# Row scatters to expert slots, each held until a step of the shared experts' products

### Which function is being tuned?

```python
scores = sigmoid(xf @ gate_w.T)
topv, topi = top_k(scores, 2)
topv = topv / topv.sum(-1)
y = mlp(xf, sw1, sw2, sw3)              # shared experts, all tokens
for e in range(16):                     # routed experts
    y = y + mlp(xf, w1[e], w2[e], w3[e]) * dw[:, e]   # dw: topv at topi, else 0
x = x + gb * y                          # mlp: (silu(x w1) * (x w3)) w2
```

### What was edited?

Each scatter gets a wait of its own ahead of it. With j = 16k + t the scatter's number (0 to 31), g = j // 8 and q = j % 8, the first four of each eight wait for the four down products of group g, one each. The other four wait for an up product: up 6 (`su_p` at 7) for all four in g = 0, up 7 and up 8 for two each in g = 1, up 10 and up 11 for two each in g = 2, and up 11 for all four in g = 3.

```diff
             for k in range(TOPK):
                 gp.wait_ge(pos_s, k + 1)
                 for t in range(TT):
+
+                    g, q = divmod(k * TT + t, 2 * GT)
+                    if q < GT:
+                        gp.wait_ge(sy_p, GT * g + q + 1)
+                    else:
+                        gp.wait_ge(su_p, (7, 8, 11, 12)[g] + ((q - GT) // 2 if g in (1, 2) else 0))
                     place_rows(k, t)
```

### Where does the old version spend its time?

How to read it: one execution, slowest core, us unless ns; L and a number is a source line. 1 busy time by engine, 2 the same in 40 slices (tenths; PEclk the granted TensorE clock), 3 DMA queues, 4 the chain that set the end, 5 groups by cost and what they waited for, 6 DMA issues and landing times.

```text
span 482.5 us, 11919 instructions
## 1 busy us (share of the span) xinstructions
PE 396.6 (82%) x4946; PEld 288.6 (60%) x4946; DVE 243.0 (50%) x471; ACT 122.4 (25%) x265; POOL 140.1 (29%) x138
## 2 busy tenths in 40 slices
PE   1818989999999898987859989869999999999000
PEld 0416868787878686866424656546777777776000
DVE  4515676757676676657463658532222222221093
ACT  1101213121313131302104320403333333343140
POOL 9000011110202020202200478712344334434262
PEclk9968999999999999999779999979999999999555
DMA  8983332724242415080200134232233332320582
GB/s 294 307 206 79 109 81 78 241 71 122 64 128 61 129 47 143 26 225 28 67 2 0 55 110 174 87 98 78 80 91 92 92 96 86 103 89 10 152 292 79
DMA packets 53323, 52.72 MB, mean 109 GB/s; under 512 B 22148, under 2 KB 48301, under 8 KB 52662
## 3 DMA queue, kind: packets, MB, share of 16 engines
q1 hardware_dynamic: 41024, 28.94, 21.8%
q0 software_dynamic: 4576, 12.40, 8.0%
q10 hardware_dynamic: 7670, 10.62, 6.5%
HBM read 28.88 MB, written 21.05 MB: 103 GB/s over the span
## 4 chain that ended last, share of the span: by engine, by line
PE 69%; DVE 9%; POOL 8%; issue 5%; DMA 5%; SPq 1%; ACT 1%; POOLq 0%; ACTq 0%; DVEq 0%
PE bank L1204 13%; PE bank L1219 8%; POOL hslots L435 7%; PE bank L1039 7%; PE bank L1012 7%; PE bank L974 6%; PE bank L1120 4%; PE bank L1027 3%; PE bank L1021 3%; PE bank L1056 3%; PE bank L991 3%; PE bank L1188 2%; PE bank L1212 2%; PE bank L1004 2%; DVE region L934 2%
## 5 line engine op out<-in xcount | busy, mean ns | idle before, releaser
L449 POOL DMA_INDIRECT yrows<-second_region,sloti x48 | 47.2, 984 | 86.8 <-ACT second_region L594 86.0
L1204 PE MATMUL bank<-region,second_region 128*128 x192 | 67.8, 478 | 0.5 <-DVE second_region L908 0.4
L908 DVE COPY second_region<-bank 128x256 f32<-128x256 f32 x48 | 20.4, 425 | 88.7 <-PE bank L1188 88.7
L1219 PE MATMUL bank<-w,second_region 88*128 x192 | 49.6, 380 | 1.1 <-ACT second_region L589 1.1
L435 POOL DMA_INDIRECT hslots<-hx,posi x32 | 36.6, 1143 | 38.9 <-DVE posi L815 29.4
L1120 PE MATMUL bank<-xT_region,sw 128*128 128x512 f32 (+1 forms) x96 | 46.4, 639 | 0.6 <-DVE second_region L701 0.6
L1204 PEld LDWEIGHTS bank<-region,second_region 128*128 128x128 f32 x192 | 33.8, 196 | 14.3 <-issue 4.5
L1012 PE MATMUL bank<-region,second_region 64*32 64x128 f32 x1024 | 37.4, 277 | 5.9 <-issue 5.9
L692 DVE RECIPROCAL second_region<-bank 128x256 f32<-128x256 f32 x16 | 28.1, 1758 | 23.4 <-PE bank L1044 23.4
L409 POOL TENSOR_TENSOR rstd2s<-ve,cft 128x2 f32<-128x2 f32 x8 | 5.5, 691 | 118.4 <-DVE ve L715 118.4
L1012 PEld LDWEIGHTS bank<-region,second_region 64*32 64x32 f32 x1024 | 26.9, 108 | 16.0 <-issue 15.9
(11 more groups left out here) (142 smaller groups left out, 605.5 us busy)
## 6 DMA issues: line engine op xcount, KB each, us to landing
hslots<-zeros ACTq DMA_DIRECT2D x8, 768.0 KB, 4.0
second_region<-hslots SPq DMA_DIRECT2D x48, 128.0 KB, 2.0
region<-vd SPq DMA_DIRECT2D x32, 128.0 KB, 3.0
region<-yrows SPq DMA_DIRECT2D x16, 256.0 KB, 5.3
modb<-moddram SPq DMA_DIRECT2D x8, 384.0 KB, 4.0
w<-w2T POOLq DMA_DIRECT2D x4, 704.0 KB, 15.8
region<-second_region SPq DMA_DIRECT2D x64, 32.0 KB, 1.9
vd<-second_region SPq DMA_DIRECT2D x8, 256.0 KB, 2.2
```

What stands on the lines that cost most here:

```text
L449: gp.indirect_dma_start(yrows, bass.IndirectOffsetOnAxis(ap=sloti[:, s:s + 1], axis=0), yo[:, s % RING, :], None, bounds_check=TOPK * T - ...
L908: dve.tensor_copy(rT[:, s % 2].rearrange("p c t -> p (c t)"), RTP).then_inc(rT_s, 1)
L1204: last = pe.matmul(UP(s), rT[:, s % 2, c, :], w13[:, c, bass.ds(experts[s], 1), :], start=c == 0, stop=c == C - 1)
L1219: last = pe.matmul(YP(s), hT2[0:IH, s % 2, k, :], w2[:, k, bass.ds(experts[s], 1), :], start=k == 0, stop=k == 1)
```

### How fast was the old version?

| what | value |
|---|---|
| time, median of 3 | 482.65 us (482.62 to 485.91) |
| the profiled execution: time, span | 484.36 us, 482.5 us |
| TensorE (PE) busy, share of span | 396.6 us, 82% |
| VectorE (DVE) busy | 243.0 us, 50% |
| ScalarE (ACT) busy | 122.4 us, 25% |
| GpSimd (POOL) busy | 140.1 us, 29% |
| the 32 scatters to `hslots` (L435), busy, mean | 36.6 us, 1143 ns |
| their share of the chain that ended last | 7% |

### What was predicted before the run?

The prediction took POOL's row of scatters, then landing and fetch, to bound the start of tile 0, with TensorE nearly balanced. The later last scatter gave a sum of +6.7 us and a time of 489.4 us, range 487.7 to 491.4.

### What happened to the run time?

The edit cost 1.3% of the run time.

The changed kernel took 490.86 us, the median of ten executions (488.88 to 498.3). Ten executions of the kernel before, the three known ones among them, have a median of 485.56 us (481.4 to 490.36). The medians lie 5.3 us apart; the ratio of 1.0132, with a 95% interval from 1.0082 to 1.0182, compares the means of the executions outside the chip's slower state, 490.95 and 484.56 us: slower by 1.3%, some 6.4 us. Three more executions of the changed kernel are on record, with 491.47, 493.04 and 498.12 us.

The account below looks back on a forecast made before the run.

Parts of the forecast that it names:

- The last eight scatters set the delay: Row's end on POOL: scatter 27 waits for the last down product, four follow; scatter 31 starts 6.3 to 7.1 us later.
- The issue after a wait: Ahead of scatter 27 on POOL: 0.81 us of issue time after its release, so it more likely starts at 316.7 us.
- The earlier waits cost nothing: Scatters before the last eight, on POOL: their waits add nothing, since the products they wait for come in time.
- TensorE takes nothing from the spacing: Shared products on TensorE: they run on without waiting for POOL, so spreading the scatters takes nothing from them.
- The rival: Scatters had held back one-hots or operands; spreading ends shared products 3 us earlier, about 486 us; no separate chance given.
- A low clock may add a little after the longer idle time: After TensorE's longer idle time: a low clock may add a little; no size given.

### Why was the prediction right in its main step and wrong in another?

The kernel became slower because tile 0 of the routed experts can't be fetched before the last of the 32 scatters has landed, and the change holds POOL back in a row of scatters that had no slack. In the kernel before the scatters followed each other from the moment their positions were known; the last landed at 317.11 us, 1.2 us after the last shared product, so the routed tiles already waited for it. With the waits TensorE stood idle for 9.91 us ahead of tile 0 where it was 3.40, and 6.5 us is the whole loss at this place; the measured ratio of 1.0132 is 6.4 us on the mean of 484.56. With the same 32 waits set on products that are long done, so that none holds, the ratio was 1.0025 (0.9984 to 1.0066): it is the holding that costs, not the instructions.

- **The last eight scatters set the delay, 6.3 to 7.1 us: right.** The last shared down product releases the 28th scatter, and four more follow at 1.27 us. With the waits of the last eight alone TensorE's idle time was 9.89 us, the same as with all of them. That all 32 follow each other at 1.27 us, as the prediction read it, is not so: five were busy for 1.17 to 3.06 us instead of 0.96, but none of the last five.
- **The issue after a wait: too large.** The prediction took 0.81 us between a release and the scatter, from the first scatter's wait for its positions. Between TensorE's last product and the scatter it released the chain of waits shows 0.27 us, so the delay is 6.5 and not 7.1.
- **"The earlier waits cost nothing, since their products come in time": wrong.** This is the step that failed: it put the waits of the first 24 scatters at nothing, and no row that it used shows when their products end. They don't come in time, since POOL would have been ready earlier: it lost 2.0 us at the first scatter, 1.5 at the fifth and 1.1 at the twenty-first. The trace of the kernel before had it already. The up product that the fifth scatter was made to wait for ends there at 278.10 us, and that scatter started at 274.91. With the waits of the first eight scatters alone tile 0 came 3.9 us later (ratio 1.0114), with those of the first 24 alone 5.1 us later (1.0124). That nothing was missing in the sum is luck in this step: the last eight waits are later still and hide the others. The costs of the waits taken alone, 5.1 us for the first 24 and 6.5 for the last eight, don't add; the latest release together with the scatters behind it counts. A reader who took the last eight waits away on the strength of that sentence would have kept 5.1 of the 6.5 us.
- **TensorE takes nothing from the spacing: right.** `sitters` and the last down group took 6.8 us before and after, at a granted clock of 1.00 in both. The rival, by which spreading the scatters would let the products end 3 us earlier, finds nothing in the trace: from the up product that runs as the scatters begin to the last down group it is 44.67 us before and 44.66 after.
- **A low clock may add a little after the longer idle time: not shown.** The tiles begin near the lower level of the clock (1.2 of 2.4 GHz) in both kernels, with a granted clock of 0.52 and 0.50 over their first 6.7 us. Up to the third tile's transposes they took 6.70 us in the kernel before and 6.90 in the changed one, but 6.54 with the waits of the last eight alone, behind the same pause as in the changed kernel (9.89 us).
- **The time, 489.4 us forecast and 490.86 measured: the starting level was off.** It was taken from three executions, 482.65 us. Ten executions of the same kernel have a median of 485.56, and 25 others 483.67, from 481.23 to 487.25. That the forecast came within 1.5 us is in part luck: the level was 2.9 us too low, and the two medians lie only 5.3 us apart where 6.7 was forecast. The step itself measured 6.5 us in the trace, and the forecast rise of 1.4% lies within the measured interval of 0.8 to 1.8%.

### What carries over to other kernels?

Before a stream of transfers is spread out, look at what waits for its last one: a row of 32 scatters whose last landing is what the next stage already waits for has no room for a pause anywhere, and a pause at the first scatter counts as much as one near the end. For each wait, reckon its release plus all the work still behind it on that engine, and take the latest; a wait that looks harmless may only be hidden behind a later one. A difference of 1% is read from a distance within the trace, here from one product to tile 0, rather than from the whole time, which varied by more than 1% without any change.

### What did the runs show of the hardware that had not been expected?

VectorE's comparisons hold POOL's scatters. In the changed kernel the one-hot comparisons and the scatters beside them read so, in VectorE's timeline:

```profile
297.07 2.29 DVE L837 TENSOR_TENSOR xT_region<-cft,posf 128x2048 bf16<-128x2048 f32 x1
...
299.88 2.28 DVE L837 TENSOR_TENSOR xT_region<-cft,posf 128x2048 bf16<-128x2048 f32 x1
```

and in POOL's:

```profile
297.13 3.07 POOL L435 DMA_INDIRECT hslots<-hx,posi  x1 [0.30 <-issue]
300.51 2.49 POOL L435 DMA_INDIRECT hslots<-hx,posi  x1 [0.30 <-issue]
303.31 0.96 POOL L435 DMA_INDIRECT hslots<-hx,posi  x1 [0.31 <-PE bank L1136]
```

A scatter that takes 0.96 us alone took 3.07 and 2.49 beside comparisons with both inputs in SBUF, while these kept their 2.29 and 2.28 us. Each of the two ended 0.84 us after its comparison. The kernel before shows the same sizes for two other scatters, the 17th and 18th where here it is the 14th and 15th, so it goes with the comparisons, and the change neither removed nor made it. The Trainium skill, "SBUF — State Buffer", section "Who interferes with whom", says that such an instruction of VectorE contends with GpSimd's reads of SBUF. The rows agree that POOL is held; that the reads are what it is held at, no run here shows.

The granted clock behind one and the same pause differed between executions. Ahead of `sitters` TensorE idles for 1.97 us in all six traces. In four of them `sitters` and the down group then took 6.8 us at a granted clock of 1.00; in the two with waits on the last eight or on the first 24 they took 8.4 us, with 0.80 over the stretch. That is 1.6 us between executions with the same work, and no run shows that the waits brought it.
